# Opening block of a decoder layer merged into the self attention's block, transposed input kept on chip for all batches

### Which function is being tuned?

```python
Q = (x @ Wq.T).reshape(Bb, Tt, H, S)
K = (x @ Wk.T).reshape(Bb, Tt, H, S)
V = (x @ Wv.T).reshape(Bb, Tt, H, HD)
dl = (x @ Wdl.T).reshape(Bb, Tt, H, LV)
A = -jnp.exp(A_log)
dt = jax.nn.softplus(x @ Wdt.T + dt_bias)
g = A[None, None, :] * dt
Lam = jax.nn.softplus(Lp[None, None] * dl)
cg = jnp.cumsum(g, axis=1)
diff = cg[:, :, None, :] - cg[:, None, :, :]
decay = jnp.exp(jnp.where(tri[None, :, :, None], diff, NEG))
lam_ts = jnp.take_along_axis(Lam[:, :, :, None, :], levels[None, :, None, :, None], axis=-1)[..., 0]
scores = jnp.einsum('bthd,bshd->bhts', Q, K) * S ** (-0.5)
Wmat = scores * jnp.transpose(decay, (0, 3, 1, 2)) * jnp.transpose(lam_ts, (0, 2, 1, 3))
Y = jnp.einsum('bhts,bshd->bthd', Wmat, V).reshape(Bb, Tt, H * HD)
o = Y @ Wout.T + x
```

### What was edited?

The opening block is gone. Its work is spread over the sections "pro" and "first" of the self attention's programs, with no barrier between. Loads are issued in one order: level weights, x of batch 0, time-step weights, x of the even batches, V weights, x of the odd batches, Q/K weights, the rest, and last x by token. The transposed x stays in `XT` (128 x 8 x 2 x 512), and the two loads per batch are left out. The time steps take 32 output columns in each of four column tiles, with the even and then the odd batches (16 matmuls in all), in place of 16 matmuls over all 128 columns. The order of work on VectorE is level polynomial, time steps and sums, `spread_sums`, level and block factors. GpSimd forms the distances as differences of the right sign, ScalarE copies the transposed decays, and TensorE transposes them in step 1 of "first". Intermediate tiles lie in parts of `o`, `n1`, `YT` and `QK` and in the banks of `psV`.

```diff
-def prologue(nc, sh, dram):
...
-        xt, xtv = sb("xt", [P, KD, T]), sb("xtv", [P, KD, T])
+        XT = sb("XT", [P, B, KD, T])
+        wdt, dtb, alog = sb("wdt", [P, KD, 3 * H]), sb("dtb", [P, 1]), sb("alog", [P, 1])
...
+        halves = lambda t: [t[:].rearrange("p a b -> p (a b)")[:, n * T:(n + 1) * T] for n in range(2)]
+        (dt_z, dt_u), (dt_g, ones), (cg, _) = halves(o), halves(n1), halves(YT)
+        dist = QK[:, 2:4, :].rearrange("p a (n t) -> p (a n) t", n=2)
+        bank = lambda n: psV[:, n // 2, n % 2 * BANK:(n % 2 + 1) * BANK]
+        BANK_CG, BANKS_DIST = 1, (2, 3, 0, 1)
...
-            sp.dma_start(xtv[:], x_of(0)).then_inc(xv_loaded, 16)
-            for dst, src in ((wdl, "WdlT"), (wv, "WvT")):
-                sp.dma_start(dst[:], dram[src].rearrange("(k p) n -> p k n", p=P)).then_inc(vl_loaded, 16)
-            sp.dma_start(lp[:], dram["Lp"].broadcast_to([P, HL])).then_inc(vl_loaded, 16)
-            sp.dma_start(xt[:], x_of(0)).then_inc(x_loaded, 16)
-            for dst, src in ((wq, "WqT"), (wk, "WkT"), (wo, "WoutT")):
-                sp.dma_start(dst[:], dram[src].rearrange("(k p) n -> p k n", p=P)).then_inc(w_loaded, 16)
+            def load_x(b):
+                sp.dma_start(XT[:, b], dram["xT"][:, b * T:(b + 1) * T].rearrange("(k p) t -> p k t", p=P)
+                             ).then_inc(xt_loaded[b], 16)
+
+            sp.dma_start(wdl[:], rows("WdlT")).then_inc(level_loaded, 16)
+            load_x(0)
+            sp.dma_start(lp[:], dram["Lp"].broadcast_to([P, HL])).then_inc(level_loaded, 16)
+            sp.dma_start(sh.tconst[:], dram["tconst"]).then_inc(level_loaded, 16)
+            sp.wait_ge(wdt_zeroed, 1)
+            sp.dma_start(wdt[:, :, H:2 * H], rows("WdtT")).then_inc(dt_loaded, 16)
+            sp.dma_start(dtb[:], dram["dt_bias"]).then_inc(dt_loaded, 16)
+            sp.dma_start(alog[:], dram["A_log"]).then_inc(dt_loaded, 16)
+            for b in range(2, B, 2):
+                load_x(b)
+            sp.dma_start(wv[:], rows("WvT")).then_inc(v_loaded, 16)
+            for b in range(1, B, 2):
+                load_x(b)
+            for dst, src in ((wq, "WqT"), (wk, "WkT")):
+                sp.dma_start(dst[:], rows(src)).then_inc(qk_loaded, 16)
+            sp.dma_start(wo[:], rows("WoutT")).then_inc(w_loaded, 16)
             for dst, src in ((lng, "ln_g"), (lnb, "ln_b")):
                 sp.dma_start(dst[:], dram[src].broadcast_to([P, D])).then_inc(w_loaded, 16)
-
-            def body(sec, b):
-                now, prev, nxt = flags(sec)
-                if now and nxt:
-
-                    sp.wait_ge(act_full, SA_ACT.latest(sec, b, (("before", "v", 0), 0)) if prev
-                               else SA_ACT.count("pro", 0, ("v", 0)))
-                    sp.dma_start(xtv[:], x_of(b + 1)).then_inc(xv_loaded, 16)
-                    sp.wait_ge(act_full, SA_ACT.count(sec, b, ("qk", PAIRS - 1)))
-                    sp.dma_start(xt[:], x_of(b + 1)).then_inc(x_loaded, 16)
-
-            sections(sp, body)
-            sp.wait_ge(x_loaded, 16 * B)
+            for b in range(B):
+                sp.dma_start(sh.x[:, G * b:G * (b + 1), :], dram["x"][b].rearrange("(g p) d -> p g d", p=P)
+                             ).then_inc(tokens_loaded, 16)
...
+                def time_steps(odd):
+
+                    for b in range(odd, B, 2):
+                        pe.wait_ge(xt_loaded[b], 16)
+                    for k in range(KD):
+                        for j in range(B // 2):
+                            w0 = H * (1 - odd)
+                            last = nc.tensor.matmul(bank(0)[BLK * j:BLK * (j + 1), :], wdt[:, k, w0:w0 + BLK],
+                                                    XT[:, 2 * j + odd, k, :], start=(odd == 0 and k == 0),
+                                                    stop=(odd == 1 and k == KD - 1))
+                    if odd:
+                        last.then_inc(dt_full, 1)
+
+                def transpose_sums():
+                    pe.wait_ge(ident_ready, 2)
+                    pe.wait_ge(cg_ready, 1)
+                    for g in range(G):
+                        last = nc.tensor.transpose(bank(BANK_CG)[:, g * P:(g + 1) * P], cg[:, g * P:(g + 1) * P], sh.ident[:])
+                    last.then_inc(cg_transposed, 1)
+
+                def transpose_distances():
+                    for n in range(4):
+                        pe.wait_ge(dist_exp, n + 1)
+                        if BANKS_DIST[n] == BANK_CG:
+                            pe.wait_ge(cgt_ready, 1)
+                        for g in range(G):
+                            last = nc.tensor.transpose(bank(BANKS_DIST[n])[:, g * P:(g + 1) * P],
+                                                       dist[:, n, g * P:(g + 1) * P], sh.ident[:])
+                        last.then_inc(dist_transposed, 1)
+
                 if sec == "pro":
-                    pe.wait_ge(vl_loaded, 16 * 3)
+                    pe.wait_ge(level_loaded, 16 * 3)
+                    pe.wait_ge(xt_loaded[0], 16)
                     project_levels(0)
-                    project_values(0, xtv)
-                    pe.wait_ge(w_loaded, 16 * 5)
+                    pe.wait_ge(dt_loaded, 16 * 3)
+                    time_steps(0)
+                    pe.wait_ge(v_loaded, 16)
+                    project_values(0, 0)
+                    time_steps(1)
                     pe.wait_ge(zeroed, 3)
+                    pe.wait_ge(qk_loaded, 16 * 2)
                     return
                 for i in range(PAIRS if now else 4):
                     one, two = sa_pair(sec, i, 1), sa_pair(sec, i, 2)
                     if two is not None:
                         states(i, two)
-                    if one is not None:
+                    opening = sec == "first" and i == 1
+                    if opening:
+                        transpose_sums()
+                    if one is not None and not opening:
 
                         scored = take_v(("score", i))
                         evacuated_a(before(i, "qk"))
                     if now:
                         qk = take_a(("qk", i))
-                        if i == 0:
-                            pe.wait_ge(x_loaded, b * 16 + 16)
                         project_qk(qk, 0, i)
+                    if opening:
+                        transpose_distances()
+                        scored = take_v(("score", i))
+                        evacuated_a(before(i, "qk"))
...
+                def token_decays():
+
+                    for n in range(4):
+                        act.wait_ge(dist_ready, n + 1)
+                        nc.scalar.activation(dist[:, n, :], dist[:, n, :], ACT.Exp).then_inc(dist_exp, 1)
+                    for n in range(4):
+                        act.wait_ge(dist_transposed, n + 1)
+                        last = nc.scalar.copy(sh.dec[:, :, n, :], bank(BANKS_DIST[n]).rearrange("p (g c) -> p g c", g=G))
+                    last.then_inc(dec_ready, 1)
+                    act.drain().then_inc(dve_evac, DVE_SLOTS)
+
                 if sec == "pro":
                     act.nop().then_inc(act_evac, ACT_SLOTS)
+                    act.wait_ge(dt_loaded, 16 * 3)
+                    nc.scalar.activation(alog[:], alog[:], ACT.Exp).then_inc(rate_ready, 1)
                     evacuate_levels()
+                    level_exponentials()
                     evacuate_values(0)
-                    level_exponentials()
-                    distances()
-                    decays()
+                    act.wait_ge(dt_abs, 1)
+                    nc.scalar.activation(dt_u, dt_g, ACT.Exp).then_inc(dt_exp, 1)
                     act.wait_ge(zeroed, 3)
...
+                    if i == 0 and sec == "first":
+                        act.wait_ge(cg_transposed, 1)
+                        nc.scalar.copy(sh.cgT[:], bank(BANK_CG).rearrange("p (g c) -> p g c", g=G)).then_inc(cgt_ready, 1)
+                        token_decays()
+                    if i == 1 and sec == "first":
+                        act.wait_ge(diff_ready, 1)
+                        nc.scalar.activation(diff[:], diff[:], ACT.Abs)
+                        act.drain()
+                        nc.scalar.activation(diff[:], diff[:], ACT.Exp, scale=-1.0).then_inc(decay_ready, 1)
...
+                def token_distances():
+
+                    pool.wait_ge(cg_ready, 1)
+                    for n in range(4):
+                        w = 64 << n
+                        v = cg.rearrange("p (b w) -> p b w", w=w)
+                        d = dist[:, n, :].rearrange("p (b w) -> p b w", w=w)
+                        turn = v[:, :, w // 2 - 1:w // 2].broadcast_to([P, T // w, w // 2])
+                        low, high = slice(0, w // 2), slice(w // 2, w)
+                        nc.gpsimd.tensor_tensor(d[:, :, low], turn, v[:, :, low], ALU.subtract)
+                        nc.gpsimd.tensor_tensor(d[:, :, high], v[:, :, high], turn, ALU.subtract).then_inc(dist_ready, 1)
+
```

(84 more changed lines are left out.)

### What does the profiler show before the change?

The page is one execution under the profiler, slowest core; times in us unless marked ns, Lnnn a source line. Parts: engine busy times, 40 slices in busy tenths (PEclk is TensorE's granted clock), DMA queues, the critical chain, the costliest instruction groups (busy, mean ns, idle before and its releaser), DMA issues. The chain is left out here.

```text
span 2029.3 us, 48825 instructions
## 1 busy us (share of the span) xinstructions
PE 1767.7 (87%) x19756; PEld 847.4 (42%) x19756; DVE 1268.6 (63%) x2435; ACT 858.0 (42%) x1031; POOL 543.2 (27%) x650
## 2 busy tenths in 40 slices
PE   3799999999998398999999989999999999976566
PEld 2556666666655222343343333333433333322224
DVE  4666666677663477867867777678678678821005
ACT  0333244333322114645645645545456546551213
POOL 0535455545512705014032041140140310000002
PEclk7899999999997669999999999999999999987775
DMA  5200000000000220211111201101111013145982
GB/s 180 81 24 3 24 24 24 3 24 24 3 13 3 64 96 2 70 45 45 38 36 49 69 1 62 56 25 48 45 49 48 22 49 131 75 176 211 421 372 97
DMA packets 64439, 143.62 MB, mean 71 GB/s; under 512 B 11376, under 2 KB 34448, under 8 KB 56048
## 3 DMA queue, kind: packets, MB, share of 16 engines
q1 hardware_dynamic: 59504, 136.29, 18.5%
q10 hardware_dynamic: 4736, 4.46, 0.7%
HBM read 97.59 MB, written 4.98 MB: 51 GB/s over the span
## 5 line engine op out<-in xcount | busy, mean ns | idle before, releaser
L1558 DVE TENSOR_REDUCE mx<-cpsV 128x1 f32<-128x512 f32 x1024 | 651.3, 684 | 228.0 <-PE cpsV L1261 214.1
L1462 ACT ACTIVATE w<-cpsA 128x1024 f32<-128x1024 f32 x512 | 496.2, 1021 | 373.7 <-PE cpsA L1329 373.6
L1261 PE MATMUL cpsV<-w 96*128 96x512 bf16 x1024 | 339.7, 403 | 63.2 <-DVE mx L1558 49.1
L1283 PE MATMUL cacc<-w 128*32 128x512 f32 x2048 | 281.1, 614 | 0.4 <-ACT w L1462 0.4
L1329 PE MATMUL cpsA<-w 99*128 99x512 bf16 x1024 | 276.9, 393 | 0.3
L1261 PEld LDWEIGHTS cpsV<-w 96*128 96x128 bf16 x1024 | 84.8, 99 | 376.9 <-DVE mx L1558 216.2
L1119 POOL TENSOR_TENSOR w<-w,zero 128x1024 bf16<-128x1024 f32 x21 | 39.7, 1892 | 645.1 <-ACTq L1435 645.1
L654 ACT COPY QK<-psA 128x1024 f32<-128x1024 f32 x64 | 64.8, 1012 | 252.2 <-PE psA L466 252.2
L1329 PEld LDWEIGHTS cpsA<-w 99*128 99x128 bf16 x1024 | 99.1, 100 | 128.2 <-ACT w L1462 11.8
L466 PE MATMUL psA<-xt,wq 128*128 128x512 f32 x256 | 133.3, 645 | 19.0 <-DMA xt<-in_xT 13.0
L744 POOL TENSOR_TENSOR VP<-V,VPF 128x128 f32<-128x128 f32 (+2 forms) x256 | 128.0, 531 | 45.7 <-PE psA L479 41.2
(11 more groups left out here) (214 smaller groups left out, 2396.5 us busy)
## 6 DMA issues: line engine op xcount, KB each, us to landing
w<-in_w SPq DMA_DIRECT2D x64, 1024.0 KB, 17.9
w<-w SPq DMA_DIRECT2D x192, 128.0 KB, 2.3
w<-w SPq DMA_DIRECT2D x192, 64.0 KB, 2.0
w<-in_ctxT SPq DMA_DIRECT2D x8, 1024.0 KB, 5.0
pro_xt<-in_xT SPq DMA_DIRECT2D x8, 512.0 KB, 7.0
x_tok<-in_x SPq DMA_DIRECT2D x8, 512.0 KB, 9.1
xtv<-in_xT SPq DMA_DIRECT2D x8, 512.0 KB, 5.0
xt<-in_xT SPq DMA_DIRECT2D x8, 512.0 KB, 4.5
```

The source lines that it names most:

```text
L1261: nc.tensor.matmul(out, Qst[q // 2][0:ROWS, hh, g * P:(g + 1) * P], Kst[q // 2][0:ROWS, hh, half * BANK:(half + 1) * BANK], start=True, st ...
L1283: last = nc.tensor.matmul(acc[BLK * jj:BLK * (jj + 1), :], Vc[:, c, 4 * q + jj, :], Pr[:, (2 * s + jj // 2) % 4, (jj % 2) * T:(jj % 2 + 1) ...
L1462: nc.scalar.activation(Pr[:, (2 * s + pp) % 4, :], src, ACT.Exp, scale=CA_SCALE).then_inc(act_evac, 1)
L1558: nc.vector.tensor_reduce(mx[:, q % 2, row, k % 2:k % 2 + 1], full(m[k]), AX_X, ALU.max).then_inc(dve_evac, 1)
```

### What were the times without the change?

| | before |
|---|---|
| time, median of 3 runs | 2028.57 us (2023.99 to 2030.28) |
| the profiled execution's own time | 2031.14 us |
| its span | 2029.3 us |
| TensorE busy | 1767.7 us, 87% of the span |
| VectorE busy | 1268.6 us, 63% |
| ScalarE busy | 858.0 us, 42% |
| GpSimd busy | 543.2 us, 27% |
| data moved by DMA | 143.62 MB |

### Did it help?

Change in run time: -2.4%.

| | before | after |
|---|---|---|
| time, median | 2028.80 us (4 runs, 2023.99 to 2030.28) | 1979.25 us (4 runs, 1978.13 to 1981.23) |
| ratio, 95% interval | | 0.9761 (0.9743 to 0.9779) |
| the profiled execution's own time | 2031.14 us | 1978.7 us |
| its span | 2029.3 us | 1976.7 us |
| TensorE busy | 1767.7 us | 1748.2 us |

The kernel is 49.55 us faster by the medians. The traces lie 52.6 us apart; the profiled execution of before lies near the upper end of its runs, so its trace shows a little more loss than the median execution has. Measured again beside the experiments, the kernel before had medians of 2027.08 and 2027.70 us, so medians of different runs are comparable to within some 2 us.

The account below looks back on a forecast made before the run. Latency of small dependent steps was taken to bound the opening, TensorE everything from the second batch on. Opening 28 + waits 13 + clock 5 - new waits 1 = 45 us, so 2028.6 - 45 = 1984 us, between 1968 and 2002.

Parts of the forecast that it names:

- Opening: Opening, up to the first scaled scores: these come at about 56 instead of 85.9, 30 us, less 2: 28 us gained.
- delay the sums by 1 us: Opening: the level polynomial on VectorE, run while inputs load, probably delays the running sums by 1 us, to about 35.
- The differences on GpSimd: Opening: after transposing and copying the sums (2) and spreading (3.5), the differences take 4.89 us, to about 46.
- 10 us were estimated: Opening, behind the differences: two ScalarE passes behind the projections' copies, then VectorE's product and transpose, 10 us together.
- 2 us were taken off: Opening: 2 us deducted from the 30 for projections on a TensorE that idled before and has the half clock.
- What began at 62.96: Opening of the kernel before: the forecast read the block's factors as coming from 62.96 on.
- Batches: Self attention's batches: 13 us of waits and 5 of clock gained, perhaps 1 lost to new waits; 17 in all.
- 13 us of waits: Batches: TensorE's seven waits for the second copy of the transposed input, 13.0 us, go.
- 5 of clock: Batches: half-clock matmuls after about three of seven waits, some 2.4 us each, 7 us; counted as 5.
- 1 for new waits: Batches: new waits there may take 1 us of the gain back.
- The later blocks: Blocks behind the batches, some 1400 us: they do not change, so 0 us was counted.
- The way to the other side: Token loads hold the chain (opening 0); lower clock costs later blocks 2%, 28 us, less 17: 2040 us; slower: chance 0.02.

### Why was the prediction right, and where it was off?

**Main cause.** The kernel became 49.6 us faster (2028.8 to 1979.25 us by the medians) for two reasons that hardly touch each other. In the opening, work that had stood in series was put side by side, and the first scaled scores (VectorE's first product of scores and decay factors, the end of the opening) came at 53.3 us instead of 85.9 (32.6 us). In the batches, TensorE, which sets the pace there, no longer waited for the reload of the transposed input, and the same matmuls took 530.6 us instead of 550.9 (20.3 us). With only the input kept on chip and the old opening the kernel took 2012.0 us, 15 under the 2027.1 of the kernel before measured beside it. With only the merged opening and a reload for each batch it took 2003.0 us, 24 under; there a reload issued behind the load of x by token delayed the first scaled scores by 7.5 us. These three make 46.7 us of the 49.6.

**Opening: direction and size held (28 forecast, 32.6 found), the steps less well.** The forecast let the level polynomial delay the sums by 1 us. It delayed nothing against the kernel before: the scan began at 33.05, before at 33.13. That was not because it costs nothing. In the changed kernel the last time-step matmul ended at 19.35, and VectorE took its result at 22.33, when the polynomial was through; with the time steps first on both engines the scan began at 29.17. The differences on GpSimd were forecast to end at 46 and ended at 43.8. Then 10 us were estimated, with ScalarE's two passes as the last link. The length was right (9.5 us), the link was not: ScalarE's passes ended at 49.74, while VectorE was still at its own level and block factors until 50.6, and its product started at once. And 2 us were taken off for projections at half clock. They were there, as the Q projections at 22.27 and 35.30 took 3.59 and 3.62 us instead of 1.88, at a granted clock of 0.50. But they cost nothing: VectorE worked without a wait for them from the sums' use at 36.16 to the scores, and from the scores on the granted clock was at its full level. Two rows were also read loosely. What began at 62.96 in the kernel before was GpSimd's differences, not the block's factors, which VectorE formed from 75.5 on; and the 7.60 us of the polynomial are seven of its nine operations (9.5 us in all, 7.7 in the changed kernel).

**What the 32.6 us consist of.** First, the distances no longer stand in front of the sums. From the scan to the sums' use it took 14.1 us before and 3.1 after; with the distances alone put back in front it took 12.6, and the scores came 8.3 us later. Second, the level branch (weight loads, projection, polynomial) runs beside the sums instead of behind them. From the sums' use to the scores it took 38.6 us before and 17.2 after; with the branch and its loads held back until the sums were there it took 32.6, and the kernel took 1993.2 us. (The scores came only 11.5 us later, as the sums were then scanned 3.9 us earlier.) Most of the remaining 6 us of that stretch came back (38.0) when the whole old order was put into one block, and they stand in front of the branch: its projection began 8.6 us behind the sums' use instead of 4.5, and took 4.38 us instead of 3.00. The last load that it needs (`lp`) was issued 1.5 us behind the sums' use instead of 1.0 us ahead of it, with the first batch's input once more in front of it, and landed after 7.1 us instead of 4.9. How much each of the two is worth was not separated. The old wait for the layer norm's weights held up only a Q projection of TensorE (0.78 us), for which VectorE did not wait.

The barrier between the blocks, which looks like the obvious cause, costs little by itself. In the kernel before VectorE stood idle for 0.39 us between its last operation of the opening block and its first of the next. The full old order in one block, without a barrier, took 61.8 us from the time steps' use to the scores, before 63.5, so the barrier and all else that differs there come to 1.7 us. What had cost was what stood behind it in series, the second round of loads first.

**The column tiles were missing from the forecast, and they carry 6 us.** The last time step was used at the same moment in both kernels (22.40 and 22.33), so the tiles seem to have done nothing. But in the changed kernel level and value projections stand in front of the time steps on TensorE. Over 128 columns the two groups of matmuls took 8.98 and 7.03 us instead of 3.64 and 1.92, and the first scaled scores came at 59.8 instead of 53.3. The tiles paid for the room that the merged work took. (The pair of 7.03 and 1.92 us is the clean one: with the distances in front again the first group took 1.92 us in its tiles too.) The Trainium skill, "TensorEngine Tiling (Array Packing)", section "Theoretical Speedup", gives up to four times for a small dimension of at most 32. This case's trace agrees: 7.03 to 1.92 us is 3.7 times for the odd batches' group.

**Batches: 17 forecast, 20.3 found by the traces.** The forecast added 13 us of waits and 5 of clock and took off 1 for new waits. The 13.0 us of waits went, and idle time fell by 12.6. No new wait came back for the 1 us that was taken off. For the clock 5 us were booked, although the forecast's own working, three stretches of some 2.4 us, came to 7; TensorE was busy 7.7 us less. This term was the one mis-sized in the batches. Three of the seven waits had been followed by a stretch at half clock, in which a projection took 3.75 us instead of 1.98. With the reload put back into the changed kernel both returned together: 9.2 us of waits, and 5.1 us of busy time with three such stretches. With the input kept on chip in the old kernel, idle time fell by 12.7 us, and one half-clock stretch stood there, behind a wait of 5.0 us of another kind. The Trainium skill, "TensorE: Matmul & The Clock Gate", section "HAM oscillation — how this bites in real kernels", describes waits for DMA that put TensorE back to half clock, so that the next group of matmuls starts cold. The trace agrees for three of the seven waits in the kernel before, the three longest (2.4 to 2.9 us, the other four 1.1 to 1.4). Length alone does not decide it, though: with the reload put back into the changed kernel, waits of 1.17, 1.18 and 1.66 us were followed by a half-clock stretch and waits of 1.16, 1.20, 1.25 and 1.57 were not. What else does stays open.

**The later blocks: 0 forecast, 0 found.** They took 1392.5 us before and 1392.8 after. The way to the other side, that TensorE fed without pauses would be granted a lower clock there, did not happen: it was 0.89 there before and 0.90 after. The tokens' load, last in the queue, did not hold the chain either: the DMA engines were nearly idle (share 0.01) from 40 us on, and VectorE came to its wait for that load at 48 and stood idle for 0.17 us there.

**Spans against medians.** The traces differ by 52.6 us and the medians by 49.6. The profiled execution of before had 2031.14 us, where its runs went from 2021.57 to 2031.65. How many half-clock stretches the other executions had is not recorded; that their number varies would explain the 3 us, but was not shown.

### What carries over to other kernels?

This opening was one path of small dependent steps. In such a place read, for each step on it, whether the next one really needs it, and put everything that only shares an engine or a block with it behind or beside it. Here the order of work and loads, with the column tiles that made room for it, was worth some 31 of the 33 us, and the barrier, with all else that differed, less than 2. An input that is small enough to stay on chip should be loaded once: here the short wait for a reload in each of seven batches cost its own length and, in three of them, half-clock time behind it. When work is merged onto one engine, look at what it now stands in front of; a reshaping that showed no gain by itself, as the column tiles did, may be what makes room.

### What did the runs show of the hardware?

- A wait of TensorE of 1.17 us for a DMA was followed by four matmuls that took 3.18 us instead of 1.96, most of the time at the lower of its two clock levels (granted clock 0.59 over these 3 us); in the same kernel a wait of 1.57 us was not followed by such a stretch (1.96 us, granted clock 1.00).
- The eight time-step matmuls of the odd batches, 512 columns in fp32 and 16 passes in the trace, took 7.03 us over 128 output columns and 1.92 us in four column tiles of 32.
- A load of 0.5 MB issued behind 4 MB in the same queue kept TensorE waiting for 11.07 us; the seven reloads of the same size in the kernel before that were waited for, issued with no other load ahead of them in the queue, landed after 3.7 to 5.5 us.
